# Second batch's four shared-expert tiles kept in SBUF and added by VectorE, not by scatter-add

### Which function is being tuned?

```python
def _moe(x, gate_w, gate_up_proj, down_proj, shared_gate_w, shared_up_w, shared_down_w):
    ...
    gx = xp[buf_tok]                                  # 64 experts x 128 rows
    gu = jnp.einsum('ech,ehi->eci', gx, gate_up_proj)
    g, u = jnp.split(gu, 2, axis=-1)
    hid = jax.nn.silu(g) * u
    eo = jnp.einsum('eci,eih->ech', hid, down_proj) * buf_w[..., None]
    routed = jnp.zeros((T + 1, h), x.dtype).at[buf_tok.reshape(-1)].add(eo.reshape(-1, h))[:T]
    shared = jax.nn.silu(xf @ shared_gate_w.T) * (xf @ shared_up_w.T) @ shared_down_w.T
    return (routed + shared).reshape(b, s, h)

x = x + _L0_xattn_ref(_layernorm(x), mask, ctx, ctx, wq, wk, wv, wo)
x = x + _L0_ffn_ref(_layernorm(x), ...)
```

### Which lines change?

The four shared tiles of the second batch (`HELD`, batch 1) are copied by ScalarE to an SBUF tile `held` and not put into the chains. At the end their rows of `out` and of `second_sum` are loaded, VectorE adds the two and then `held`, and the sums are stored; the merge leaves this batch out. The chains count their own items (`q`), so which table and buffer an item has changes with its place. The last two tiles of batch 2 go to two PSUM banks that the experts no longer need.

```diff
-CHAINED = len(SETS)
-def added_before(r):
-    return len(range(LEAD_TILES + (r - LEAD_TILES) % 2, r, 2)) * 16
+HELD = B - 3
+CHAIN = [what for what in SETS[LEAD_TILES:] if what[0] == "expert" or what[1][0] != HELD]
+CHAIN_NO = {what: q for q, what in enumerate(CHAIN)}
+def added_before(q):
+    return q // 2 * 16
...
+    def tile_bank(r):
+        if r < len(SETS) - 2:
+            return ps_dn[:, r % 2, :]
+        return (ps_xgT, ps_hidT)[r - (len(SETS) - 2)][:, :]
...
         sp.wait_ge(chains_done, 1)
+        sp.dma_start(held_base, rows_of(t["out"], HELD)).then_inc(held_out_loaded, 16)
         sp.dma_start(base_rows, out_of_last).then_inc(out_loaded, 16)
+        for i in range(NT):
+            sp.wait_ge(held_added, i + 1)
+            sp.dma_start(rows_of(t["out"], HELD)[:, i, :], held_second[:, i, :]).then_inc(tiles_stored, 16)
...
         def add_rows(what):
-            r = SET_NO[what]
-            if r >= LEAD_TILES + 2:
-                pool.wait_ge(added[r % 2], added_before(r))
-            pool.wait_ge(eo_ready, r + 1)
-            pool.indirect_dma_start(out=(t["out"], second_sum)[r % 2], out_offset=index(what),
-                                    in_=eo[r % EO], in_offset=None,
-                                    compute_op=ALU.add).then_inc(added[r % 2], 16)
+            q = CHAIN_NO[what]
+            if q >= 2:
+                pool.wait_ge(added[q % 2], added_before(q))
+            pool.wait_ge(eo_ready, SET_NO[what] + 1)
+            pool.indirect_dma_start(out=(t["out"], second_sum)[q % 2], out_offset=index(what),
+                                    in_=eo[(LEAD_TILES + q) % EO], in_offset=None,
+                                    compute_op=ALU.add).then_inc(added[q % 2], 16)
...
+        pool.dma_start(held_second, rows_of(second_sum, HELD)).then_inc(held_second_loaded, 16)
+        pool.dma_start(second_rows, rows_of(second_sum, LAST)).then_inc(second_loaded, 16)
-        merge(0, LAST).then_inc(summed, 16)
+        merge(0, HELD).then_inc(summed, 16)
         merge(LAST + 1, B).then_inc(summed, 16)
...
         def out_rows(what):
             r = SET_NO[what]
             act.wait_ge(dn_full, r + 1)
+            if r >= LEAD_TILES and what not in CHAIN_NO:
+                act.activation(held[:, what[1][1], :], ps_dn[:, r % 2, :], ACT.Copy).then_inc(eo_ready, 1)
+                return
...
                 if n[1] == 0:
+                    dve.wait_ge(held_second_loaded, 16)
+                    dve.wait_ge(held_out_loaded, 16)
+                    for i in range(NT):
+                        dve.tensor_tensor(held_second[:, i, :], held_second[:, i, :], held_base[:, i, :],
+                                          ALU.add).then_inc(held_rows_added, 1)
+                    for i in range(NT):
+                        dve.wait_ge(held_rows_added, i + 1)
+                        dve.tensor_tensor(held_second[:, i, :], held_second[:, i, :], held[:, i, :],
+                                          ALU.add).then_inc(held_added, 1)
                     dve.wait_ge(second_loaded, 16)
...
-        if b == LAST and i >= 2:
-            pe.wait_ge(tile_added, i - 1)
+        if b == LAST and i == 2:
+            pe.wait_ge(xgT_low, E)
+        elif b == LAST and i == 3:
+            pe.wait_ge(hidT_low, E)
```

More of the change, by code:

```diff
@@ L1394, in experts @@
     gu.append((halves(gu_hi1), gu_lo1))
-    for n, above in enumerate((3, 3, 15, 7)):
+    for n, above in enumerate((3, 3, 15 - NT, 7)):
+        if n == 2:
+            held = sb("held", [P, NT, D])
         sb(f"above_product{n}", [P, above * D])
@@ L1444, in experts @@
     last_rows_added = sem("last_rows_added")
+    held_second_loaded = sem("held_second_loaded")
+    held_out_loaded = sem("held_out_loaded")
+    held_rows_added = sem("held_rows_added")
+    held_added = sem("held_added")
     tile_added = sem("tile_added")
@@ L1461, in banks_before, with rows_of @@
         return max(0, n - 1) if n < LEAD_PAIRS or n == len(PAIRS) - 1 else n
+    def rows_of(table, b):
+        return table[b * S:(b + 1) * S, :].rearrange("(i p) d -> p i d", p=P)
     def load_weights(sp, n):
@@ L1504, in sync @@
         load_x2T(sp, 2)
-        out_of_last = t["out"][LAST * S:(LAST + 1) * S, :].rearrange("(i p) d -> p i d", p=P)
+        out_of_last = rows_of(t["out"], LAST)
         sp.wait_ge(weights_split, len(PIECES))
         sp.wait_ge(chains_done, 1)
+        sp.dma_start(held_base, rows_of(t["out"], HELD)).then_inc(held_out_loaded, 16)
         sp.dma_start(base_rows, out_of_last).then_inc(out_loaded, 16)
+        for i in range(NT):
+            sp.wait_ge(held_added, i + 1)
+            sp.dma_start(rows_of(t["out"], HELD)[:, i, :], held_second[:, i, :]).then_inc(tiles_stored, 16)
         for n, tile in enumerate(TILES_OF[LAST]):
@@ L1516, in experts @@
     base_rows = raw[1][:, :].rearrange("p (i d) -> p i d", d=D)
+    held_second = raw[2][:, :].rearrange("p (i d) -> p i d", d=D)
+    held_base = raw[3][:, :].rearrange("p (i d) -> p i d", d=D)
     def gpsimd(pool):
@@ L1557, in gpsimd @@
             add_rows(("expert", e))
-            if e in EVENT_AT and EVENT_AT[e][0] == "down":
+            if e in EVENT_AT and EVENT_AT[e][0] == "down" and EVENT_AT[e][1][0] != HELD:
                 add_rows(("shared", EVENT_AT[e][1]))
@@ L1565, in gpsimd @@
         for n in range(2):
-            pool.wait_ge(added[n], added_before(CHAINED + n))
+            pool.wait_ge(added[n], added_before(len(CHAIN) + n))
         pool.nop().then_inc(chains_done, 1)
         pool.wait_ge(weights_split, len(PIECES))
-        pool.dma_start(second_rows, second_sum[LAST * S:(LAST + 1) * S, :].rearrange("(i p) d -> p i d", p=P)
-                       ).then_inc(second_loaded, 16)
-        merge(0, LAST).then_inc(summed, 16)
+        pool.dma_start(held_second, rows_of(second_sum, HELD)).then_inc(held_second_loaded, 16)
+        pool.dma_start(second_rows, rows_of(second_sum, LAST)).then_inc(second_loaded, 16)
+        merge(0, HELD).then_inc(summed, 16)
         merge(LAST + 1, B).then_inc(summed, 16)
         pool.wait_ge(summed, 32)
-        pool.wait_ge(tiles_stored, 16 * NT)
+        pool.wait_ge(tiles_stored, 2 * 16 * NT)
     def act_weights(act, first, past):
@@ L1626, in out_rows @@
             act.wait_ge(dn_full, r + 1)
-            if r >= EO + LEAD_TILES:
-                act.wait_ge(added[r % 2], added_before(r - EO + 2))
-            elif r >= EO:
+            if r >= LEAD_TILES and what not in CHAIN_NO:
+                act.activation(held[:, what[1][1], :], ps_dn[:, r % 2, :], ACT.Copy).then_inc(eo_ready, 1)
+                return
+            s = r if r < LEAD_TILES else LEAD_TILES + CHAIN_NO[what]
+            if s >= EO + LEAD_TILES:
+                act.wait_ge(added[s % 2], added_before(CHAIN_NO[what] - EO + 2))
+            elif s >= EO:
                 act.wait_ge(lead_stored, LEAD_TILES * 16)
             scale = tab[:, what[1], 1:2] if what[0] == "expert" else 1.0
-            act.activation(eo[r % EO], ps_dn[:, r % 2, :], ACT.Copy, scale=scale).then_inc(eo_ready, 1)
+            act.activation(eo[s % EO], ps_dn[:, r % 2, :], ACT.Copy, scale=scale).then_inc(eo_ready, 1)
         def lead_rows(i):
@@ L1752, in step @@
                 dve.wait_ge(last_rows_added, n[1] + 1)
-                dve.tensor_tensor(eo[r % EO], ps_dn[:, r % 2, :], second_rows[:, n[1], :],
+                dve.tensor_tensor(eo[r % EO], tile_bank(r), second_rows[:, n[1], :],
                                   ALU.add).then_inc(tile_added, 1)
@@ L1808, in shared_down @@
         for m in range(3):
-            last = product(pe, ps_dn[:, r % 2, :], [h[:, m, cols(i)] for h in kept.shidT],
+            last = product(pe, tile_bank(r), [h[:, m, cols(i)] for h in kept.shidT],
                            [h[:, m, :] for h in kept.sd], m == 0, m == 2)
```

### What did one profiled run look like?

How to read it: one execution, slowest core, us unless ns; L and a number is a source line. 1 busy time by engine, 2 the same in 40 slices (tenths; PEclk the granted TensorE clock), 3 DMA queues, 4 the chain that set the end, 5 groups by cost and what they waited for, 6 DMA issues and landing times.

```text
span 784.9 us, 10788 instructions
## 1 busy us (share of the span) xinstructions
PE 748.3 (95%) x3718; PEld 632.5 (81%) x3718; DVE 611.3 (78%) x1206; ACT 449.5 (57%) x795; POOL 310.6 (40%) x258
## 2 busy tenths in 40 slices
PE   7999999999899998999999999999999999889983
PEld 5887888878788887888888889989888888778772
DVE  6548577877688686784686899999999999879722
ACT  4424333423425234253144899998998999879710
POOL 3000010555005640066215355566666655655530
PEclk9999999999999999999999999999999999999998
DMA  5932567635696346352666999999999999999878
GB/s 176 274 69 108 174 198 270 156 110 166 208 304 188 72 168 235 128 148 82 230 242 219 357 350 359 355 349 342 354 342 350 351 348 356 346 328 335 201 170 205
DMA packets 93157, 190.84 MB, mean 243 GB/s; under 512 B 26784, under 2 KB 39456, under 8 KB 89504
## 3 DMA queue, kind: packets, MB, share of 16 engines
q1 hardware_dynamic: 58144, 143.41, 50.9%
q0 software_dynamic: 18480, 39.93, 21.9%
q10 hardware_dynamic: 16480, 6.82, 3.7%
HBM read 143.33 MB, written 42.87 MB: 237 GB/s over the span
## 4 chain that ended last, share of the span: by engine, by line
PE 55%; DMA 15%; POOL 10%; issue 9%; DVE 3%; ACT 3%; ACTq 3%; POOLq 0%; SPq 0%
PE bank L1277 9%; PE bank L1278 9%; PE bank L1279 9%; DMA out_rows<-product,idx_all 4%; POOL out_rows L1538 3%; POOL second_sum L1538 3%; PE scores L1277 3%; PE scores L1279 3%; PE scores L1278 3%; DMA second_sum<-eo,idx_all 3%; DMA out_rows<-eo,idx_all 2%; PE ps_gu L1277 2%; PE ps_gu L1279 2%; PE ps_gu L1278 2%; POOL xg L1530 2%
## 5 line engine op out<-in xcount | busy, mean ns | idle before, releaser
L513 POOL DMA_INDIRECT table<-rows,slot x72 | 84.6, 1175 | 143.6 <-DVEq L1012 110.7
L1682 DVE TENSOR_TENSOR gu_lo<-raw,gu_hi 128x768 fp32r<-128x768 f32 x126 | 120.3, 956 | 11.6 <-ACT gu_hi L1581 10.0
L1581 ACT ACTIVATE gu_hi<-raw 128x768 fp32r<-128x768 f32 x128 | 107.2, 840 | 0.0
L1277 PE MATMUL ps_gu<-gu_hi,xgT_hi 128*128 128x384 f32 x256 | 91.4, 357 | 0.0
L1279 PE MATMUL ps_gu<-gu_hi,xgT_lo 128*128 128x384 f32 x256 | 86.3, 337 | 0.0
L1278 PE MATMUL ps_gu<-gu_lo,xgT_hi 128*128 128x384 f32 x256 | 86.1, 336 | 0.0
L548 ACT ACTIVATE qT<-bank 128x512 fp32r<-128x512 f32 x32 | 18.8, 597 | 113.0 <-PE bank L1279 69.6
L1530 POOL DMA_INDIRECT xg<-x_rows,idx_all x39 | 47.0, 1205 | 45.6 <-PE ps_xgT L1818 19.7
L553 ACT ACTIVATE pbuf<-scores,negmax 128x1024 f32<-128x1024 f32 x16 | 17.8, 1113 | 64.0 <-DVE negmax L752 53.5
L694 DVE TENSOR_TENSOR qT<-bank,qT 128x512 fp32r<-128x512 f32 x32 | 21.6, 681 | 42.1 <-ACT qT L548 42.1
L1538 POOL DMA_INDIRECT out_rows<-product,idx_all x24 | 40.1, 1671 | 24.3 <-DMA out_rows<-product,idx_all 12.1
(11 more groups left out here) (302 smaller groups left out, 2199.9 us busy)
## 6 DMA issues: line engine op xcount, KB each, us to landing
raw<-expert_in SPq DMA_DIRECT2D x64, 1024.0 KB, 11.9
rest<-rest_in SPq DMA_DIRECT2D x32, 256.0 KB, 12.0
x_rows<-pbuf SPq DMA_DIRECT2D x17, 256.0 KB, 2.1
stage<-wkT_in SPq DMA_DIRECT2D x4, 1024.0 KB, 5.4
stage<-ctxT_in SPq DMA_DIRECT2D x4, 1024.0 KB, 7.3
stage<-wvT_in SPq DMA_DIRECT2D x4, 1024.0 KB, 5.3
stage<-ctx_in SPq DMA_DIRECT2D x4, 1024.0 KB, 9.3
stage<-woT_in SPq DMA_DIRECT2D x4, 1024.0 KB, 8.5
```

Of the source, the lines that this page charges most:

```text
L513: pool.indirect_dma_start(out=table, out_offset=bass.IndirectOffsetOnAxis(ap=slot[:, i, k:k + 1], axis=0), in_=rows[:, i, k, :], in_offset ...
L1277: pe.matmul(out, still[0], moving[0], start=first, stop=False)
L1581: act.activation(gu[n % GU_SLOTS][0][part], gate_up_of(n, part), ACT.Copy).then_inc(weights_high, 1)
L1682: return dve.tensor_tensor(lo, x, hi.bitcast(F32), ALU.subtract)
```

### What were the times without the change?

| what | value |
|---|---|
| time, median of 3 runs | 782.11 us (781.05 to 785.34) |
| the profiled execution | 786.68 us, span 784.9 us |
| busy share of the span | PE 95%, DVE 78%, ACT 57%, POOL 40% |
| 640 to 680 us, busy | PE 39.51 us, DVE 38.11, ACT 35.93 |
| 680 to 700 us, busy | PE 16.10 us, DVE 13.83, ACT 15.16 |
| 760 to 785 us | PE 10.36 us busy, DMA engines 0.91 |
| first and last scatter-add issued | 444.6 us, 751.9 us |

### Faster or slower?

Run time went down by 1.2%.

| | before | after |
|---|---|---|
| median | 783.0 us (4 runs, 781.05 to 785.34) | 773.92 us (4 runs, 773.34 to 775.82) |
| ratio | | 0.9883, 95% interval 0.9853 to 0.9912 |
| profiled execution | 786.68 us | 773.92 us |
| its span | 784.9 us | 772.1 us |

The kernel became 9.1 us faster. (The median of before differs a little from experiment to experiment, 783.0 to 784.7 us, because it is taken over the runs made beside each kernel. A ratio is always to those.)

What follows compares the result with a forecast made beforehand. The prediction took the two scatter-add chains to keep pace with the engines' expert work, their lag paid at the end. Terms -7, -2, +3.5, -1 gave about -6.5 us, from 782.1 to 775.5 us, 8 times in 10 between 770 and 782.

Steps and rivals of the forecast that it cites:

- the chains, in which every add waits about 8 us for the one before it, set the end: Expert stage: a chain link costs about 8.7 us, 4.3 us per item, so 72 items fill 312 us.
- the add of the last expert would follow its eviction at once: End of the chains: adds end 5 to 6 us after the last eviction, near 750 us, 7 us sooner.
- the chains' saving: Both scatter-add chains: without four items each is two links shorter, 17 us of chain time, more than the lag.
- TensorE's wait near 690 us: Expert stage, just after the second batch's tiles enter the chain: 1 to 3 us of TensorE's wait come back.
- 3 to 4 us more in transfers: End, DMA engines full: a 1 MB merge leaves, two 1 MB loads and a 1 MB store come.
- the 1 MB of merges that is left out: End: worth about 5 us, by the 3 MB that end some 22 us after issue.
- the two spare PSUM banks: Last two tiles at the end: the banks take a wait of about 2 us off TensorE.
- VectorE's eight adds: End: 0.6 us each, before the last tiles, mostly while the merges run.
- second term: TensorE's wait near 690 us coming back: 1 to 3 us expected, -2 in the sum.
- third one: More transfer at the end, where the DMA engines are full: 3 to 4 us, +3.5 in the sum.
- the first and the fourth: First: adds end sooner behind the last eviction, -7. Fourth: -1, last in the sum, after VectorE's adds and the spare banks.

### Why was the prediction right?

The forecast was 775.5 us, 6.5 us less than before, and 773.92 us was measured, 9.1 us less than the 783.0 us of before. The main cause of the gain is that the two chains of scatter-adds, in which each add waits for the one before it to land, no longer lag behind the experts. Taking four of 72 items out of them, just where they had fallen furthest behind, shortened the stretch from the first add to the last from 307.3 to 295.9 us. The lag of an item is the time from the end of its eviction by ScalarE to the issue of its add; it had reached 17.2 us near the second batch's third tile, and with the four tiles out it was about 4 us there.

- That the chains, in which every add waits about 8 us for the one before it, set the end, and not the engines' work: right. With the four tiles left out of the chains and no work at the end the kernel took 771.5 us; with eight left out 771.6 us. Once the lag is gone, fewer items bring nothing.
- That the add of the last expert would follow its eviction at once, worth 7 us: right in kind and size. The distance from last eviction to last add fell from 8.1 to 1.8 us, 6.3 us. The forecast also put the chains' saving at 17 us, more than the lag. Of that only 11.4 us were taken back, because lag and stall were then gone.
- That 1 to 3 us of TensorE's wait near 690 us would come back: too small. It is the term that was mis-sized. The stretch from first add to last eviction fell by 5.1 us, from 299.1 to 294.1 (298.6 to 301.0 and 294.1 to 296.2 us over all profiles with 72 and with 68 items). TensorE's busy time between 680 and 700 us rose from 16.10 to 19.25 us, and the stall before had gone on behind 700 us. Two things passed the lag on to TensorE. With a seventh buffer between ScalarE and the adds ScalarE waited less (3.4 us for 5.5), but TensorE then waited 5.1 us for gathers that GpSimd issues in order behind its adds, and the time stayed at 782.7 us.
- That the end would cost 3 to 4 us more in transfers: right in kind, 2.4 us in size. With that work alone and all 72 items the kernel took 785.8 us, 2.3 us more than before. The stretch behind the last add lasts 32.5 to 33.1 us in every profile with the old end, and 34.4 to 35.6 us with the new one and the loads of the second table ahead of the merges. The forecast took 5 us off for the 1 MB of merges that is left out, from 3 MB that end 22 us after issue. That quotient is 7.4 us, and by it the term would have been about 1 us; 5 us is the distance at which the 1 MB merge landed behind the 2 MB one (22.2 and 17.2 us from issue). The measured term lies between the two.
- That the two spare PSUM banks bring 1 us: they bring nothing that can be measured. Alone they gave 783.3 us, ratio 1.0001 (0.998 to 1.0023), because the stores that come sooner land beside merges that keep the DMA engines full.
- That VectorE's eight adds run mostly while the merges do: right. They fall between 752.6 and 757.6 us, and the two merges, issued at 743.8 and 744.4 us, land at 760.5 and 766.1 us. Starting half of the loads sooner and moving the held tiles' add forward changed nothing (775.4 us), since VectorE still came to its adds only behind the last piece of the shared expert.

The terms as measured are -6.3, -5.1, +2.4 and 0, together -9.0 us, against -7, -2, +3.5 and -1. The too small second term and the too large third one make 4.2 us more gain than was forecast; the first and the fourth, which promised 1.7 us too much, hid part of it. That the forecast lies within 2 us of the measured time is owed in part to these errors of opposite sign.

The place of the four tiles matters as much as their number. When four tiles 18 to 27 experts earlier were left out instead, the kernel took 777.1 us, 5.6 us more than with these four out and without the work at the end. The engines' stall went there too, but the last add was 8.3 us behind its eviction, as in the kernel before. A chain that has no lag can't save up for a burst later.

### What carries over to other kernels?

Where a chain of dependent transfers runs beside the engines, plot the lag of its items, the issue of each less the end of what made it, and look where it grows: an item taken out counts only if the lag stands from there to the end, and its worth ends when the lag is gone. A full ring of buffers is a symptom; one more buffer moves the stall to the next thing in the same queue. At an end full of transfers, look at the order in which they land, and try the loads on which other work waits ahead of the bulk on the bulk's own queue; here moving them to another queue, beside the bulk, cost 4 us.

### What did the runs show of the hardware?

An indirect add of a 128x512 tile took 8.2 us from issue to landing in the median, while the DMA engines were full, and 4.7 to 6.1 us for the last eight adds of the expert stage, when the weights' loads were over. The latency that bounds the chain thus seems partly a matter of load. In the kernel before, with nothing left out, a lag of 16 us melted to 7.5 us over the last ten items. The Trainium skill, in "DMA: Bandwidth & Descriptors", section "Latency and other measured facts", says that lighter load on HBM means a smaller fixed cost; the trace agrees in direction, with a step of about 3.5 us from the median add to the shortest one. How much of that step is the fixed cost and how much the time of the data themselves, which also share the engines with the loads, no run tells apart.

Loads on another queue than the merges fared worse than loads ahead of them on the same one. The two 1 MB loads of the second table took 11.5 us in the median when they were issued 1.7 and 0.8 us ahead of the merges on the merges' own queue, and 21.3 us when they were issued 0.6 and 0.2 us ahead of them on the hardware queue, behind the two loads of the output table. What share of this is the queue, what share the loads in front, and what share the shorter head start was not told apart.
